# Edge tiles of a four-layer graph network: first relation layer computed transposed, link tables cleared after the first gathers, dense slots of two stages placed later

**Trace summary.** How to read it: one execution, slowest core, us unless ns; L and a number is a source line. 1 busy time by engine, 2 the same in 40 slices (tenths; PEclk the granted TensorE clock), 3 DMA queues, 4 the chain that set the end, 5 groups by cost and what they waited for, 6 DMA issues and landing times. The chain is left out here.

```text
span 2260.2 us, 49652 instructions
## 1 busy us (share of the span) xinstructions
PE 2005.3 (89%) x12267; PEld 1557.5 (69%) x12267; DVE 1795.4 (79%) x5771; ACT 1469.8 (65%) x4784; POOL 1390.3 (62%) x1681
## 2 busy tenths in 40 slices
PE   4999999999778859997777998688699999799995
PEld 3888788888666649996666997477566666455552
DVE  4767899999759958885785886599688888698885
ACT  1778777778669957775666887389644444355553
POOL 2554888888337865554885764244365565478886
PEclk9999999999989969998999999799899999899997
DMA  7676788777545545655786554456523332212221
GB/s 133 224 236 209 265 263 264 263 262 261 168 159 183 174 143 168 191 179 169 236 259 190 179 189 155 127 179 219 189 69 87 87 91 80 61 55 63 67 66 37
DMA packets 289322, 372.91 MB, mean 165 GB/s; under 512 B 58598, under 2 KB 142321, under 8 KB 289044
## 3 DMA queue, kind: packets, MB, share of 16 engines
q1 hardware_dynamic: 251426, 319.08, 44.2%
q0 software_dynamic: 25088, 50.17, 7.9%
q10 hardware_dynamic: 12530, 0.50, 0.4%
HBM read 165.12 MB, written 205.75 MB: 164 GB/s over the span
## 5 line engine op out<-in xcount | busy, mean ns | idle before, releaser
L2065 DVE SCALAR_TENSOR_TENSOR phase_added<-phase_p_w,relation,phase_added 128x128 f32<-128x128 f32 x1176 | 338.1, 344 | 11.5 <-PE phase_p_w L1977 8.7
L1977 PE MATMUL phase_p_w<-w_rel,phase_rowsT 128*128 128x512 f32 (+1 forms) x588 | 255.1, 527 | 0.4 <-ACT phase_rowsT L2031 0.4
L1977 PE MATMUL phase_p_w<-w_rel2c,phase_rowsT 128*128 128x512 f32 (+1 forms) x588 | 240.0, 527 | 0.4 <-ACT phase_rowsT L2031 0.4
L262 ACT ACTIVATE phase_sq<-phase_y 128x512 f32<-128x512 f32 x294 | 181.2, 631 | 86.3 <-DVE phase_y L395 82.9
L497 POOL TENSOR_TENSOR phase_o<-phase_y,phase_r 128x512 f32<-128x512 f32 x98 | 104.9, 1070 | 196.8 <-DVE phase_r L288 104.9
L829 POOL DMA_INDIRECT phase_rows<-H,src_row x196 | 191.9, 979 | 54.5 <-issue 39.0
L829 POOL DMA_INDIRECT phase_rows<-X,src_row x196 | 187.3, 955 | 60.5 <-PE phase_p_T L1659 36.0
L325 PEld LDWEIGHTS phase_p_h<-W2c,phase_g 128*128 128x128 f32 x1568 | 192.8, 199 | 33.0 <-issue 33.0
L408 POOL TENSOR_TENSOR phase_x<-phase_y,phase_r 128x512 f32<-128x512 f32 x98 | 104.5, 1066 | 176.0 <-DVE phase_r L288 175.1
L325 PE MATMUL phase_p_h<-W2c,phase_g 128*128 128x128 f32 x1568 | 199.2, 283 | 13.6 <-DVE phase_y L386 13.5
L332 PE MATMUL phase_p_g<-phase_x1T,W 128*128 128x512 f32 x392 | 204.1, 602 | 3.3 <-ACT phase_x1T L272 2.0
(11 more groups left out here) (274 smaller groups left out, 6359.4 us busy)
## 6 DMA issues: line engine op xcount, KB each, us to landing
H<-phase_h SPq DMA_DIRECT2D x196, 256.0 KB, 3.2
X<-phase_x SPq DMA_DIRECT2D x196, 256.0 KB, 4.3
phase_same<-same_keys SPq DMA_DIRECT2D x168, 256.0 KB
phase_xT<-in_x_columns SPq DMA_DIRECT2D x98, 256.0 KB
Z<-phase_x SPq DMA_DIRECT2D x98, 256.0 KB, 2.4
phase_x<-X SPq DMA_DIRECT2D x98, 256.0 KB
out<-phase_o SPq DMA_DIRECT2D x98, 256.0 KB
H<-R SPq DMA_DIRECT2D x48, 256.0 KB, 2.5
```

Of the source, the lines that this page charges most:

```text
L262: act.activation(self.buf(dst, g)[:, :, :], self.buf(src, g)[:, :, :], ACT.Square).then_inc(self.S[dst], 1)
L1977: nc.tensor.matmul(p_w[(PARTS * (t % UNROLL) + n) % BANKS][:, 0:b - a, :], rowsT[v][:, :], w[:, a:b, :], start=True, stop=True).then_inc(s ...
L2065: nc.vector.scalar_tensor_tensor(out=added[v][r % 2][:, :], in0=p_w[(PARTS * (t % UNROLL) + n) % BANKS][:, r % RG, :], scalar=plane(D["rel ...
```

**Timings so far.**

- time, median of 3 runs (lowest to highest): 2266.57 us (2264.99 to 2267.72)
- profiled execution: its own time, span of the trace: 2262.74 us, 2260.2 us
- busy of the span: TensorE, VectorE, ScalarE, GpSimd: 89%, 79%, 65%, 62%
- mean granted TensorE clock: 0.957
- chain that ended last, by engine: TensorE 12%, GpSimd 1%
- weighted addition of the relation stages on VectorE, reading PSUM (L2065): 344 ns
- product with the relation matrices (L1977), mean of its forms: 527 ns

**Computes.**

```python
def _rgcn_layer(x, src, dst, edge_type, w_rel, root, bias):
    N = x.shape[0]
    seg = dst * NUM_REL + edge_type
    xs = x[src]
    sums = jax.ops.segment_sum(xs, seg, num_segments=N * NUM_REL)
    cnt = jax.ops.segment_sum(jnp.ones(seg.shape, x.dtype), seg, num_segments=N * NUM_REL)
    mean = (sums / jnp.maximum(cnt, 1.0)[:, None]).reshape(N, NUM_REL, -1)
    return jnp.einsum('nrd,rdo->no', mean, w_rel) + x @ root + bias
...
h = jax.nn.relu(_rgcn_layer(x, src, dst, edge_type, w_rel1, root1, b1))
return _rgcn_layer(h, src, dst, edge_type, w_rel2, root2, b2)
...
x = _layernorm(x + _L0_gnn_ref(...))   # attention
x = _layernorm(x + _L1_gnn_ref(...))   # GCN, two layers
x = _layernorm(x + _L2_gnn_ref(...))   # GAT
x = _layernorm(x + _L3_gnn_ref(...))   # relation layers, as above
return x
```

**Patch.** The first relation stage sums transposed: the joined tile is the stationary operand and `same` the moving one, so the sum stands with features on partitions. The link product goes; the marks are loaded spread over all partitions, and VectorE forms `whole` as marks times the last column of the tile before plus the sum in PSUM, where ScalarE copied it before. The root part is added by GpSimd instead of VectorE, so the GAT row stage makes it transposed too: four tiles share one PSUM bank, one copy and one product, and ScalarE adds the bias, which VectorE added tile by tile before. Six other stages clear their link tables after the first gather (or product) is issued; the clear of the first relation stage goes. Two stages place their dense slots by a power of the step, 1.4 and 1.3, that leaves fewer to the early steps and more to the late ones.

```diff
--- before
+++ after
...
         self.dense, self.next = dense, 0
 
-    def take(self, steps, count):
+    def take(self, steps, count, late=1.0):
         first = self.next
         self.next = min(first + count, self.dense.SLOTS)
         n = self.next - first
-        return [range(first + n * k // steps, first + n * (k + 1) // steps) for k in range(steps)]
-
-    def rest(self, steps):
-        return self.take(steps, self.dense.SLOTS)
+        up_to = [first + int(n * (k / steps) ** late) for k in range(steps)] + [self.next]
+        return [range(a, b) for a, b in itertools.pairwise(up_to)]
+
+    def rest(self, steps, late=1.0):
+        return self.take(steps, self.dense.SLOTS, late)
 
 
...
     NAMES = " ".join(f"tables_loaded{n}" for n in range(LOADS)) + " link_cleared"
 
-    def __init__(self, nc, m, io, s, used, backwards=False):
-        self.io, self.s, self.used, self.backwards = io, s, used, backwards
+    def __init__(self, nc, m, io, s, used, backwards=False, spread=False):
+        self.io, self.s, self.used, self.backwards, self.spread = io, s, used, backwards, spread
         self.same_ = [m.sb(f"same{n}", [F, UNROLL, F]) for n in range(LOADS)]
         self.link_ = [m.sb(f"link{n}", [F, UNROLL, F]) for n in range(LOADS)]
...
     def load(self, sp, j):
         n, tiles, count = j % LOADS, self.first(j), tiles_in(j)
-        if j < LOADS:
-            sp.wait_ge(self.s["link_cleared"], n + 1)
         wait(sp, self.s[self.used], UNROLL * (j - LOADS + 1))
         sp.dma_start(self.same_[n][:, 0:count, :], self.io["same"][:, tiles:tiles + count, :]).then_inc(self.s[f"tables_loaded{n}"], 16)
-        sp.dma_start(self.link_[n][self.slot:self.slot + 1, 0:count, :].rearrange("p t e -> p (t e)"),
-                     self.marks[tiles:tiles + count, :].rearrange("(a t) e -> a (t e)", a=1)).then_inc(self.s[f"tables_loaded{n}"], 16)
+        if self.spread:
+            marks = self.marks[tiles:tiles + count, :].rearrange("t e -> (t e)")
+            sp.dma_start(self.link_[n][:, 0:count, :].rearrange("p t e -> p (t e)"), row_vector(marks)).then_inc(self.s[f"tables_loaded{n}"], 16)
+        else:
+            if j < LOADS:
+                sp.wait_ge(self.s["link_cleared"], n + 1)
+            sp.dma_start(self.link_[n][self.slot:self.slot + 1, 0:count, :].rearrange("p t e -> p (t e)"),
+                         self.marks[tiles:tiles + count, :].rearrange("(a t) e -> a (t e)", a=1)).then_inc(self.s[f"tables_loaded{n}"], 16)
 
     def step(self, sp, k):
...
     width = F + HEADS + RELATIONS
     STEPS = T + 19
-    places = beside.rest(STEPS)
+    places = beside.rest(STEPS, 1.4)
     with Phase(nc) as m:
         four = lambda name, c: [m.sb(f"{name}{u}", [F, UNROLL, c]) for u in range(2)]
...
             def _(pool):
                 m.clear_ended(pool)
-                loads.clear(pool)
-
-                def step(k):
+
+                def step(k):
+                    if k == 1:
+                        loads.clear(pool)
                     if (t := at(k, 0)) is not None:
                         wait(pool, s["summed"], t // UNROLL * UNROLL - UNROLL)
...
     width = F + H4
     STEPS = T + 27
-    places = beside.rest(STEPS)
+    places = beside.rest(STEPS, 1.3)
     with Phase(nc) as m:
         four = lambda name, c: [m.sb(f"{name}{u}", [F, UNROLL, c]) for u in range(2)]
         whole, message, low, grown = four("whole", width), four("message", width), four("low", F), four("grown", F)
         mean = m.sb("mean_h", [F, UNROLL, F])
-        x3T = [m.sb(f"x3T{u}", [F, F]) for u in range(2)]
+        x3T = four("x3T", F)
         inverse = m.sb("inverse", [F, UNROLL, H4])
         p_sum, p_T, p_root = ([m.pb(f"{n}{u}", [F, 512]) for u in range(2)] for n in ("p_sum", "p_T", "p_root"))
...
                         last.then_inc(s["summed"], 1)
                     if (t := at(k, 20)) is not None:
-                        v = t % 2
+                        j, u = t // UNROLL, t % UNROLL
                         pe.wait_ge(s["normal_full"], t + 1)
-                        wait(pe, s["x3T_full"], t - 1)
-                        nc.tensor.transpose(p_T[v][:, 0:F], plane(D["Y"], t, 0, F), W["ident"][:, :]).then_inc(s["x3_transposed"], 1)
-                    if (t := at(k, 22)) is not None:
-                        v = t % 2
-                        pe.wait_ge(s["x3T_full"], t + 1)
-                        wait(pe, s["root_full"], t - 1)
-                        nc.tensor.matmul(p_root[v][:, 0:F], x3T[v][:, :], W["root1"][:, :], start=True, stop=True).then_inc(s["root_multiplied"], 1)
+                        wait(pe, s["x3T_full"], j - 1)
+                        nc.tensor.transpose(p_T[j % 2][:, u * F:(u + 1) * F], plane(D["Y"], t, 0, F), W["ident"][:, :]).then_inc(s["x3_transposed"], 1)
+                    if (t := at(k, 22)) is not None and ends_pass(t):
+                        j, a, b = pass_of(t)
+                        pe.wait_ge(s["x3T_full"], j + 1)
+                        wait(pe, s["root_full"], j - 1)
+                        nc.tensor.matmul(p_root[j % 2][:, 0:(b - a) * F], W["root1"][:, :], x3T[j % 2][:, 0:b - a, :],
+                                         start=True, stop=True).then_inc(s["root_multiplied"], 1)
                 over_all_tiles(step, places, lambda i: beside.dense.pe(pe, i))
 
...
                         wait(act, s["y_full"], j - 1)
                         act.activation(grown[j % 2][:, 0:n, :], low[j % 2][:, 0:n, :], ACT.Exp).then_inc(s["grown_full"], 1)
-                    if (t := at(k, 21)) is not None:
-                        v = t % 2
+                    if (t := at(k, 23)) is not None and ends_pass(t):
+                        j, a, b = pass_of(t)
+                        act.wait_ge(s["root_multiplied"], j + 1)
+                        act.activation(D["R"][:, a:b, :].rearrange("p t f -> p (t f)"), p_root[j % 2][:, 0:(b - a) * F], ACT.Identity,
+                                       bias=W["b_root1"][:, :]).then_inc(s["root_full"], 1)
+                    if (t := at(k, 21)) is not None and ends_pass(t):
+                        j, a, b = pass_of(t)
                         act.wait_ge(s["x3_transposed"], t + 1)
-                        wait(act, s["root_multiplied"], t - 1)
-                        act.copy(x3T[v][:, :], p_T[v][:, 0:F]).then_inc(s["x3T_full"], 1)
+                        wait(act, s["root_multiplied"], j - 1)
+                        act.copy(x3T[j % 2][:, 0:b - a, :].rearrange("p t f -> p (t f)"), p_T[j % 2][:, 0:(b - a) * F]).then_inc(s["x3T_full"], 1)
                     if (t := at(k, 13)) is not None:
                         norm.logarithm(act, t)
...
                     if (t := at(k, 10)) is not None:
                         norm.statistics(dve, plane(D["Y"], t, 0, F), s["y_full"], t, t // UNROLL + 1)
-                    if (t := at(k, 23)) is not None:
-                        dve.wait_ge(s["root_multiplied"], t + 1)
-                        nc.vector.tensor_tensor(plane(D["R"], t, 0, F), p_root[t % 2][:, 0:F], W["b_root1_rows"][:, :], ALU.add).then_inc(s["root_full"], 1)
                 over_all_tiles(step, places, lambda i: beside.dense.dve(dve, i))
 
...
                     if (t := at(k, 24)) is not None and ends_pass(t):
                         a = t // UNROLL * UNROLL
-                        sp.wait_ge(s["root_full"], t + 1)
+                        sp.wait_ge(s["root_full"], t // UNROLL + 1)
                         sp.dma_start(io["x_root"][:, a:t + 1, :], D["R"][:, a:t + 1, :]).then_inc(s["root_stored"], 16)
                 over_all_tiles(step, places, lambda i: beside.dense.sp(sp, i))
...
                     "root_loaded0 root_loaded1 root_loaded2 root_loaded3 pre_full h_full h_transposed hT_full "
                     "out_multiplied y_full y_biased stored")
-        loads = TileLoads(nc, m, io, s, "summed")
+        loads = TileLoads(nc, m, io, s, "whole_full" if hidden else "summed", spread=hidden)
         if hidden:
             root = [m.sb(f"root{u}", [F, F]) for u in range(UNROLL)]
-            p_hT, p_out = m.pb("p_hT", [F, 512]), m.pb("p_out", [F, 512])
+            p_h, p_out = m.pb("p_h", [F, 512]), m.pb("p_out", [F, 512])
             mean = m.sb("mean_weight", [F, RELATIONS])
             hT, pre = two("hT"), two("pre")
...
             def _(pool):
                 m.clear_ended(pool)
-                loads.clear(pool)
                 for k in range(-3, STEPS):
+                    if not hidden and k == -1:
+                        loads.clear(pool)
                     if (t := at(k + 3, 0)) is not None:
                         gather_tile(pool, table, column(D["src_row"], t), rows_, gathered, s["transposed"], t)
...
                         pool.tensor_tensor(joined[v][:, :], added[v][0][:, :], added[v][1][:, :], ALU.add).then_inc(s["joined_full"], 1)
                     if hidden:
+                        if (t := at(k, 5)) is not None:
```

(75 more changed lines are left out.)

**After the run.** New time over old: 0.9964, so close to no change.

| | before | after |
|---|---|---|
| time, median (lowest to highest) | 2266.1 us (2264.99 to 2267.72) | 2258.74 us (2256.33 to 2259.34) |
| ratio after to before, 95% interval | | 0.9964 (0.9954 to 0.9974) |
| profiled execution: its own time, span | 2262.74 us, 2260.2 us | 2259.20 us, 2257.3 us |
| busy: TensorE, VectorE, ScalarE, GpSimd | 89%, 79%, 65%, 62% | 88%, 78%, 65%, 63% |

What follows compares the result with a forecast made beforehand. The prediction took TensorE to pace the first relation stage, and ScalarE to become the limit in the GAT row stage in place of VectorE. Terms 18 + 6 + 5 + 1 = 30 us gave 2237 us, range 2222 to 2254 us.

Steps and rivals of the forecast that it cites:

- the transposed first relation stage: First relation stage: taking the link product off TensorE, which sets the pace, gains 18 us.
- the moved clears of the link tables: Seven stages clear for 1.5 us first on GpSimd; six issuing gathers or products first and one clearing nothing gain 6 us.
- the GAT row stage: VectorE loses 98 additions of 274 ns, ScalarE's copies go from 27 to 34 us with biased reads; ScalarE limits, 5 us gained.
- the placement of dense slots: Dense slots placed later gain 1 us, sign uncertain.
- the 21 us of the count: First relation stage: 256 of 3584 streamed columns go, about 0.22 us a tile, 21 us over 98 tiles.
- a tight VectorE: First relation stage: VectorE's 2.70 us busy a tile beside TensorE's 2.82 is tight, so 18 us is counted.
- VectorE pacing the stage: Slower case: VectorE paces the relation stage at 3.1 us a tile, dense slots cost 10 us, 2275 us; slower chance 0.03.
- the records' 0.39 us: First relation stage: the link product's matmul pair by records, 0.39 us a tile, called too much since records overlap.

**Why the prediction missed: the root part, made four tiles at a time with its bias read on ScalarE, cost the GAT row stage 14 us.**

The kernel became 0.36% faster (0.9964, 0.9954 to 0.9974), some 8 us of 2266. The forecast was 30 us: 18 from the transposed first relation stage, 6 from the moved clears of the link tables, 5 from the GAT row stage, 1 from the placement of dense slots. The direction was right; the step that failed is the GAT row stage, 19 us off its term, and the term for the clears was some 4 us too large.

**GAT row stage, forecast 5 us gained, measured 14 us lost (169.0 to 183.0 us).** This stage also makes the root part of the relation layer that follows (each node's row times that layer's root matrix, plus a bias). The change makes it transposed, four tiles in one copy on ScalarE and one product, and lets ScalarE add the bias as it reads the product, where VectorE added it tile by tile. The forecast held that VectorE, the fullest engine (19.18 of 20 us busy), would lose 98 additions, that ScalarE (18.64 of 20) would get some 7 us more work and become the limit, and that 5 us would be gained. That does not follow from these numbers: 7 us over a stage of 169 us are 0.8 us in 20, so ScalarE would stand at an estimated 19.5 us, above the 19.18 us of the limit that it replaced; summed over the whole stage it is 139.7 and 7 us, level with VectorE's 148.0. The work was sized about right; ScalarE's busy time rose by 8.1 us (139.68 to 147.78). What the forecast put at nothing is where this work stands. ScalarE also copies each tile's sum out of PSUM, and TensorE needs that copy for the next tile's link product (the one that carries a sum on from tile to tile). TensorE's wait for the copy rose from 5.4 to 21.6 us, ScalarE itself waited 12.1 us for the root product, and VectorE's wait for ScalarE's exponentials rose from 0.2 to 16.1 us. VectorE's 17 us less of work did not shorten the stage.

That the root part is the cause was shown by undoing it: with the root part of this stage tile by tile again, the bias back on VectorE by the same kind of addition (274 ns) and the dense slots even, everything else of the change kept, the stage took 168.8 us, TensorE's wait for the copy was 5.6 us, and the call took 2245.13 us, 0.9909 (0.9893 to 0.9926) of the kernel before. Even slots alone left the stage at 183.5 us, so it is the root part. Inside it, two halves show in the traces:

- ScalarE's biased read. Moved alone to VectorE, still 512 columns at a time, the stage fell to 175.5 us, 7.5 us of the 14. How much of that is the read's work and how much the wait for the product stays open: with the read one step later the wait fell from 12.1 to 0.5 us and the stage to 175.9 us, but the call's ratio (0.9959, 0.9945 to 0.9973) didn't move beyond its interval.
- The grouping by four tiles. With the read on VectorE and even slots the stage took 173.8 us, 5.0 us longer than tile by tile, although ScalarE was busy 134.2 us against 140.0. TensorE waited 18.2 us for the copied sum, against 5.6 us; 15.6 of the 18.2 us fell where ScalarE had the four-tile copy to do between one copy of a sum and the next. That the long copy, in ScalarE's order ahead of the short one, lengthens the stage is the reading of these waits; no run changed its length or its place alone, and the 5.0 us rest on one trace of each. By call time the two kernels lie within each other's intervals (0.9921 and 0.9909).

The remaining 1.7 us (175.5 to 173.8 us) went with the even slots, and the calls do not tell them from nothing. The wait for the copied sum shows where the chain is held up and not by how much: it was 21.0 us with the read one step later, where the stage took 175.9 us, and 4.9 us tile by tile with a dearer form of the addition on VectorE, where it also took 175.9 us.

The Trainium skill, page "Perfetto Trace Analysis", section "Optimizing Scalar/DVE Operations", says that work may go from VectorE to ScalarE when VectorE is saturated, and that breaking up instructions may help where an engine that isn't saturated causes bubbles on another. The trace agrees with the second: grouping four copies of 273 ns into one of 583 ns saved ScalarE time, and TensorE's wait grew from 5.6 to 18.2 us in the kernels that differ by the grouping. On the first, VectorE was at 19.18 of 20 us here, but the receiver was at 18.64, and the stage grew by 14.0 us.

**First relation stage, forecast 18 us gained, measured 18.8 us (315.5 to 296.7 us).** TensorE set the pace before and after (20.00 of 20 us busy in both); a tile streams 3584 columns, of which the link product's 256 went, counted as 0.22 us, and the time per tile fell from 3.04 to 2.79 us. From the first to the last product with the relation matrices the stage took 274.7 us, 296.4 before: 21.7 us less, near the 21 us of the count, of which the forecast had kept back 3 us for a tight VectorE. The end behind the last of these products grew from 11.5 to 15.0 us, which the forecast had not set out, and the start, now without its clear, took 7.0 in place of 7.6 us. So the mechanism was right, and that the sum came so near to 18 is in part luck. VectorE with the carry (338 ns, for an addition of 282 ns) reached 18.53 of 20 us, and the weight loads waited 20.3 us of a stretch of 240 us for its weighted additions, but TensorE's products show no idle time: VectorE pacing the stage was the way in which the forecast saw the time end slower, and it did not come about.

**Clears, forecast 6 us gained, some 2 us measured.** With the clears put back ahead in the six stages that moved them the call took 0.9972 (0.9960 to 0.9985) of the kernel before, against 0.9964 with them moved; the intervals overlap. The forecast took 6 of at most 10 us of clearing, 1.5 us in each of seven stages, as gained. The clear moved behind the first gather only: in the first GCN stage the second gather began 2.62 us after the stage's start, before 2.89 us. The gain shows in the second relation stage, where two gathers go ahead of the clear: 315.3 to 315.8 us with it moved, 317.5 us with it put back, 317.7 us before. In the other stages it is not seen beyond the scatter between traces.

**Dense slots later, forecast 1 us with an uncertain sign, not settled.** In the GAT row stage even slots gave 183.5 us against 183.0 with the change as it is, and 173.8 against 175.5 with the biased read on VectorE; both differences of the calls lie within the intervals. In the attention row stage the placement was not tried by itself; that stage measured 161.8 us, before 163.2 us, and 161.4 to 163.3 us in the other traces with the same placement.

**What to carry to other kernels.**

Before work goes from the fullest engine to the next, add it to the receiver's busy time and see whether the receiver would then be the fuller one, and look at what else the receiver does: where it holds a copy that the next tile's product waits for, an instruction put ahead of that copy, or a grouping that makes one longer, can delay the chain, and the row to look at is that copy's waiter (here 5.4 us before, 21.6 us after). That row finds the place; the price came from undoing the change. Count columns, not matmul records, when a product leaves a stage that TensorE paces; here 256 of 3584 columns, counted as 0.22 us a tile, gave 0.25 us, while the records' 0.39 us would have misled. Moving a fixed cost behind the first of many gathers may gain little: here 1.5 us of clearing, moved, brought the second gather forward by 0.27 us in the first GCN stage.

**What the runs showed of the hardware.**

Adding a per-partition bias to a 128x128 sum in PSUM took VectorE 335 ns as a tensor-scalar operation and 274 ns as a tensor-tensor operation with the same bias broadcast along the row; over the 98 tiles of a stage in which VectorE was busier than ScalarE and TensorE, and with the rest of the kernel the same, the stage took 175.9 and 168.8 us.

ScalarE's copies from PSUM took 273 ns for 128x128 and 583 ns for 128x512. The Trainium skill, page "VectorE: DVE Perf Modes", section "The TRN2 errata — SBUF-src ops pay a fixed extra latency per instruction", gives a fixed part of 172 cycles and one cycle a column at 1.2 GHz; an estimate by that page is 250 and 570 ns, so the traces lie 9% and 2% above it.
